# Uint8 weights: the subtraction of 128 moved from accumulating DMAs to VectorE, small tables on ScalarE's DMA queue, and the small product spread over the casts of x

### Which function is being tuned?

```python
def attn(u):                                   # u = layernorm(x)
    state = u @ W_b_rank @ W_b_state           # 2048 -> 64 -> 256
    state = apply_butterfly(state, A_factors)  # 8 levels of 2x2
    return state @ W_c_rank @ W_c_model + D_vec * u    # 256 -> 64 -> 2048
def ffn(h):                                    # h = layernorm(x)
    Wg = (gate_w - 128) * gate_scale[:, None]  # [8192, 2048], Wu the same
    Wd = (down_w - 128) * down_scale[:, None]  # [2048, 8192]
    return (silu(h @ Wg.T) * (h @ Wu.T)) @ Wd.T
x = x + attn(layernorm(x))
x = x + ffn(layernorm(x))
```

### What was edited?

The accumulating DMAs become plain ones that convert uint8 to bf16; VectorE subtracts 128 in place from each landed tile, and TensorE waits for that subtraction. The presets, on GpSimd and on VectorE, are gone, and a tile's next load waits for its last use alone. The five tables that the front stage needs first are issued on ScalarE's queue. The butterfly, the centring of `W_b_rank` and the small product are put between the casts of x and between the matmuls on them.

```diff
@@ gpsimd
-            g.dma_start(af_sb[:, :], af_d[0:1, :].to_broadcast([64, 32])).then_inc(af_in, 16)
-            g.dma_start(q0_sb[:, :], wbs_d[:, :]).then_inc(af_in, 16)
-            g.dma_start(wbr_f[:, :], wbr_d[:, :]).then_inc(wbr_in, 16)
-            g.dma_start(wcr_sb[:, :], wcr_d[:, :]).then_inc(att_in, 16)
-            g.dma_start(dv_sb[:, :], dv_d[:, :]).then_inc(att_in, 16)
...
-            for m in range(4):
-                g.memset(wgbuf[:, m * D:(m + 1) * D], -128.0)
-                g.memset(wubuf[:, m * D:(m + 1) * D], -128.0)
-            g.memset(wd_grp[:, :], -128.0)
-            g.drain().then_inc(wbuf_preset, 1)
-            g.wait_ge(wbuf_preset, 1)
             g.wait_ge(x_in[NX - 1], 16)
             for m in range(4):
-                g.dma_start(wgbuf[:, m * D:(m + 1) * D], wg_d[m, :, :],
-                            accum_op=ALU.add).then_inc(wg_in[m], 16)
...
+                g.dma_start(wgbuf[:, m * D:(m + 1) * D], wg_d[m, :, :]).then_inc(wg_in[m], 16)
...
             for gr in range(NG):
                 if gr > 0:
-                    g.wait_ge(wd_preset, gr)
+                    g.wait_ge(down_mm, 32 * gr)
...
                 for mp in range(8 * gr + 4, min(8 * gr + 12, MC)):
                     b = mp % 4
-                    g.wait_ge(wgu_preset, mp - 3)
+                    g.wait_ge(h_done, 2 * (mp - 3))
...
@@ tensor
-            t.wait_ge(ident_set, 1)
-            t.wait_ge(bfly, 16)
-            t.matmul(small[:, H:H + 64], q0_sb[:, 0:128], ident[0:64, 0:64], ...
             for k in range(KC):
                 t.wait_ge(x_cast, k + 1)
+                if k == 0:
+                    t.wait_ge(wbr_cent, 1)
+                if k == 8:
+                    t.wait_ge(ident_set, 1)
+                    t.wait_ge(bfly, 16)
+                    t.matmul(small[:, H:H + 64], q0_sb[:, 0:128], ident[0:64, 0:64], ...
+                if k == 11:
+                    t.wait_ge(att_in, 32)
+                    t.wait_ge(qt_cp, 1)
+                    t.matmul(small[0:64, 0:64], qt_sb[:, 0:64], wcr_sb[:, 0:64], ...
...
-                        t.wait_ge(wg_in[m % 4], 16 * (m // 4 + 1))
-                        t.wait_ge(wu_in[m % 4], 16 * (m // 4 + 1))
+                        t.wait_ge(wgu_cent, 2 * m + 2)
...
-                t.wait_ge(wd_in, 32 * (gr + 1))
+                t.wait_ge(wd_cent, GS * (gr + 1))
@@ scalar
+            s.dma_start(af_sb[:, :], af_d[0:1, :].to_broadcast([64, 32])).then_inc(af_in, 16)
+            s.dma_start(q0_sb[:, :], wbs_d[:, :]).then_inc(af_in, 16)
+            s.dma_start(wbr_f[:, :], wbr_d[:, :]).then_inc(wbr_in, 16)
+            s.dma_start(wcr_sb[:, :], wcr_d[:, :]).then_inc(att_in, 16)
+            s.dma_start(dv_sb[:, :], dv_d[:, :]).then_inc(att_in, 16)
             s.wait_ge(ones_set, 3)
@@ vector
-            v.memset(wbr_c[:, :], 0.0)
-            v.memset(negc[:, :], -128.0)
+            v.memset(wbr_c[:, :].rearrange("p (k r) -> p k r", r=128)[:, :, 64:128], 0.0)
...
+            def center_gu(mp):
+                b = (mp % 4) * D
+                v.wait_ge(wg_in[mp % 4], 16 * (mp // 4 + 1))
+                v.tensor_scalar_add(wgbuf[:, b:b + D], wgbuf[:, b:b + D],
+                                    -128.0).then_inc(wgu_cent, 1)
+                v.wait_ge(wu_in[mp % 4], 16 * (mp // 4 + 1))
+                v.tensor_scalar_add(wubuf[:, b:b + D], wubuf[:, b:b + D],
+                                    -128.0).then_inc(wgu_cent, 1)
+            def center_wd(gr, j):
+                v.wait_ge(wd_in, 32 * gr + 16 * (j // 4 + 1))
+                v.tensor_scalar_add(wd_grp[:, j * D:(j + 1) * D], wd_grp[:, j * D:(j + 1) * D],
+                                    -128.0).then_inc(wd_cent, 1)
             for k in range(KC):
                 v.wait_ge(x_in[k * NX // KC], 16)
                 v.tensor_copy(xlnk(k), xk(k)).then_inc(x_cast, 1)
+                if k in (0, 2, 4, 6):
+                    v.wait_ge(af_in, 32)
+                    butterfly(k)
+                    butterfly(k + 1)
                 if k == 1:
+                    v.wait_ge(wmean_mm, 1)
+                    v.scalar_tensor_tensor(wbr_c ...).then_inc(wbr_cent, 1)
+                if k == 9:
                     v.wait_ge(qt_mm, 1)
                     v.tensor_copy(qt_sb[:, :], small[:, H:H + 128]).then_inc(qt_cp, 1)
...
+                if k == 12:
                     v.wait_ge(g_mm, 1)
                     v.tensor_copy(g_sb[:, :], small[0:64, 0:64]).then_inc(g_cp, 1)
...
+            for mp in range(2):
+                center_gu(mp)
             v.wait_ge(ln2_mm, KC)
...
+            center_gu(2)
             for gr in range(NG):
-                if gr > 0:
-                    v.wait_ge(down_mm, 32 * gr)
-                    for j in range(2 * GS):
-                        v.tensor_max(wd_grp[:, j * (D // 2):(j + 1) * (D // 2)],
-                                     negc[:, :], negc[:, :])
-                    v.drain().then_inc(wd_preset, 1)
                 for i in range(2 * GS):
...
-                    if hh == 1 and ml < 6 and m + 4 < MC:
-                        preset_gu(m + 4)
+                    if hh == 1 and m + 3 < MC:
+                        center_gu(m + 3)
+                    if hh == 0 and ml >= 4:
+                        center_wd(gr, 2 * (ml - 4))
+                        center_wd(gr, 2 * (ml - 4) + 1)
```

More of the change, by code:

```diff
@@ L53, in build_nc @@
     wd_grp = sb("wd_grp", [128, GS * D], BF16)
-    negc = sb("negc", [128, D // 2], BF16)
     gs_sb = sb("gs_sb", [128, MC], F32)
@@ L104, in build_nc @@
     att_in = sem("att_in")
+    t3w_in = sem("t3w_in")
     scl_in = sem("scl_in")
@@ L109, in build_nc @@
     ident_set = sem("ident_set")
-    wbuf_preset = sem("wbuf_preset")
     ones_set = sem("ones_set")
@@ L144, in build_nc @@
     h_done = sem("h_done")
-    wgu_preset = sem("wgu_preset")
-    wd_preset = sem("wd_preset")
+    wgu_cent = sem("wgu_cent")
+    wd_cent = sem("wd_cent")
     down_mm = sem("down_mm")
@@ L185, in _ @@
         def _(g):
-            g.dma_start(af_sb[:, :], af_d[0:1, :].to_broadcast([64, 32])).then_inc(af_in, 16)
-            g.dma_start(q0_sb[:, :], wbs_d[:, :]).then_inc(af_in, 16)
-            g.dma_start(wbr_f[:, :], wbr_d[:, :]).then_inc(wbr_in, 16)
-            g.dma_start(wcr_sb[:, :], wcr_d[:, :]).then_inc(att_in, 16)
-            g.dma_start(dv_sb[:, :], dv_d[:, :]).then_inc(att_in, 16)
-            g.dma_start(t3w[0:64, :], wcm_d[:, :]).then_inc(att_in, 16)
-            g.dma_start(t3w[64:65, :], dvr_d[:, :]).then_inc(att_in, 16)
+            g.dma_start(t3w[0:64, :], wcm_d[:, :]).then_inc(t3w_in, 16)
+            g.dma_start(t3w[64:65, :], dvr_d[:, :]).then_inc(t3w_in, 16)
             g.dma_start(gs_sb[:, :], gsc_d[:, :]).then_inc(scl_in, 16)
@@ L199, in _ @@
                             fill=0.0).then_inc(ident_set, 1)
-            for m in range(4):
-                g.memset(wgbuf[:, m * D:(m + 1) * D], -128.0)
-                g.memset(wubuf[:, m * D:(m + 1) * D], -128.0)
-            g.memset(wd_grp[:, :], -128.0)
-            g.drain().then_inc(wbuf_preset, 1)
-            g.wait_ge(wbuf_preset, 1)
             g.wait_ge(x_in[NX - 1], 16)
             for m in range(4):
-                g.dma_start(wgbuf[:, m * D:(m + 1) * D], wg_d[m, :, :],
-                            accum_op=ALU.add).then_inc(wg_in[m], 16)
-                g.dma_start(wubuf[:, m * D:(m + 1) * D], wu_d[m, :, :],
-                            accum_op=ALU.add).then_inc(wu_in[m], 16)
+                g.dma_start(wgbuf[:, m * D:(m + 1) * D], wg_d[m, :, :]).then_inc(wg_in[m], 16)
+                g.dma_start(wubuf[:, m * D:(m + 1) * D], wu_d[m, :, :]).then_inc(wu_in[m], 16)
             wgv = wd_grp[:, :].rearrange("p (g h) -> p g h", h=D)
@@ L214, in _ @@
                 if gr > 0:
-                    g.wait_ge(wd_preset, gr)
+                    g.wait_ge(down_mm, 32 * gr)
                 wdv = wd_d[gr * GS:(gr + 1) * GS, :, :].rearrange("g p h -> p g h")
[L217 to L220, removed]
+                g.dma_start(wgv[:, 0:4, :], wdv[:, 0:4, :]).then_inc(wd_in, 16)
+                g.dma_start(wgv[:, 4:8, :], wdv[:, 4:8, :]).then_inc(wd_in, 16)
                 for mp in range(8 * gr + 4, min(8 * gr + 12, MC)):
                     b = mp % 4
-                    g.wait_ge(wgu_preset, mp - 3)
[L224 to L227, removed]
+                    g.wait_ge(h_done, 2 * (mp - 3))
+                    g.dma_start(wgbuf[:, b * D:(b + 1) * D], wg_d[mp, :, :]).then_inc(wg_in[b], 16)
+                    g.dma_start(wubuf[:, b * D:(b + 1) * D], wu_d[mp, :, :]).then_inc(wu_in[b], 16)
         @blk.tensor
@@ L256, in _ @@
                 t.wait_ge(x_cast, k + 1)
+                if k == 0:
[3 more added lines that the diff above has]
+                    t.wait_ge(bfly, 16)
+                    t.matmul(small[:, H:H + 64], q0_sb[:, 0:128], ident[0:64, 0:64],
+                             start=True, stop=True)
```

(40 more changed lines are left out.)

### What does the profiler show before the change?

The page is one execution under the profiler, slowest core; times in us unless marked ns, Lnnn a source line. Parts: engine busy times, 40 slices in busy tenths (PEclk is TensorE's granted clock), DMA queues, the critical chain, the costliest instruction groups (busy, mean ns, idle before and its releaser), DMA issues.

```text
span 1477.9 us, 15933 instructions; the slowest of 8 cores (1475.9 to 1477.9 us)
## 1 busy us (share of the span) xinstructions
PE 1401.7 (95%) x6442; PEld 634.4 (43%) x6442; DVE 608.9 (41%) x901; ACT 145.8 (10%) x190; POOL 166.8 (11%) x168
## 2 busy tenths in 40 slices
PE   1688999999999999999999999999999999999998
PEld 1333444444444444444444444444444444444443
DVE  7777323452155222552245222553245322552134
ACT  1372100000100010001000100000100010001000
POOL 9200110010000110011000100011000110011000
PEclk9999999999999999999999999999999999999999
DMA  8910441164221931255320841246320841236113
GB/s 254 205 24 0 86 84 31 29 138 91 57 57 19 181 60 37 48 114 114 57 57 1 176 81 29 57 90 128 69 57 0 172 86 29 58 65 135 29 71 157
DMA packets 31911, 119.47 MB, mean 81 GB/s; under 512 B 2864, under 2 KB 2912, under 8 KB 31840
## 3 DMA queue, kind: packets, MB, share of 16 engines
q0 software_dynamic: 27360, 101.68, 34.9%
q1 hardware_dynamic: 4480, 16.78, 3.1%
HBM read 60.00 MB, written 8.39 MB: 46 GB/s over the span
## 4 chain that ended last, share of the span: by engine, by line
PE 94%; DVE 4%; issue 1%; DMA 1%; ACT 0%; DVEq 0%; POOL 0%; ACTq 0%; POOLq 0%
PE bank L356 30%; PE bank L342 29%; PE bank L346 29%; DVE q_sb L430 2%; PE bank L321 1%; PE bank L325 1%; DMA q_sb<-wbs_d 1%; PE bank L302 1%; PE bank L259 1%; PE bank L304 1%; PE bank L262 1%; PE bank L306 1%; PE bank L268 0%; DVE h_sb L527 0%; PE bank L291 0%
## 5 line engine op out<-in xcount | busy, mean ns | idle before, releaser
L342 PE MATMUL bank<-xln,wgbuf 128*128 128x512 bf16 x1984 | 448.4, 379 | 10.3 <-DVE x_sb L538 8.5
L356 PE MATMUL bank<-h_sb,wd_grp 128*128 128x512 bf16 x2048 | 443.3, 379 | 8.6 <-DVE h_sb L527 8.6
L346 PE MATMUL bank<-xln,wubuf 128*128 128x512 bf16 x1984 | 448.5, 379 | 0.0
L527 DVE SCALAR_TENSOR_TENSOR h_sb<-bank,us_sb,sg_sb 128x512 bf16<-128x512 f32 x128 | 95.9, 751 | 605.6 <-PE bank L346 592.7
L356 PEld LDWEIGHTS bank<-h_sb,wd_grp 128*128 128x128 bf16 x2048 | 199.7, 98 | 252.2 <-issue 12.3
L342 PEld LDWEIGHTS bank<-xln,wgbuf 128*128 128x128 bf16 x1984 | 193.5, 98 | 246.3 <-issue 14.0
L346 PEld LDWEIGHTS bank<-xln,wubuf 128*128 128x128 bf16 x1984 | 194.0, 98 | 234.2
L538 DVE SCALAR_TENSOR_TENSOR x_sb<-bank,ds_sb,x_sb 128x512 f32<-128x512 f32 x256 | 191.0, 751 | 226.7 <-PE bank L356 226.7
L408 ACT ACTIVATE sg_sb<-bank,gs_sb 128x512 f32<-128x512 f32 x128 | 87.8, 687 | 1173.1 <-PE bank L342 1170.0
L224 POOL DMA_DIRECT2D wgbuf<-wg_d x60 | 51.7, 862 | 869.2 <-DVEq L511 869.2
L510 DVE TENSOR_TENSOR wubuf<-negc 128x1024 bf16<-128x1024 bf16 x120 | 77.2, 686 | 0.0
(11 more groups left out here) (79 smaller groups left out, 318.4 us busy)
## 6 DMA issues: line engine op xcount, KB each, us to landing
wgbuf<-wg_d POOLq DMA_DIRECT2D x64, 512.0 KB, 5.2
wubuf<-wu_d POOLq DMA_DIRECT2D x64, 512.0 KB, 7.3
wd_grp<-wd_d POOLq DMA_DIRECT2D x16, 2048.0 KB, 21.9
x_sb<-u_in SPq DMA_DIRECT2D x8, 1024.0 KB, 21.9
out_d<-x_sb SPq DMA_DIRECT2D x16, 512.0 KB, 2.7
wbr_f<-wbr_d POOLq DMA_DIRECT2D x1, 512.0 KB, 11.4
t3w<-wcm_d POOLq DMA_DIRECT2D x1, 256.0 KB, 12.8
q_sb<-wbs_d POOLq DMA_DIRECT2D x1, 64.0 KB, 9.0
```

The source lines that it names most:

```text
L342: mm = t.matmul(GB[i % 4], gate_w(m, k), xlnk(k, lo, hi), start=(k == 0), stop=(k == KC - 1))
L346: mm = t.matmul(UB[i % 4], up_w(m, k), xlnk(k, lo, hi), start=(k == 0), stop=(k == KC - 1))
L356: mm = t.matmul(DB[sl % 4], wd_grp[:, ml * D + c * 128:ml * D + (c + 1) * 128], h_sb[:, ml * T + hh * H:ml * T + (hh + 1) * H], start=(ml ...
L527: v.scalar_tensor_tensor(h_sb[:, ml * T + hh * H:ml * T + (hh + 1) * H], UB[i % 4], us_sb[:, m:m + 1], sg_sb[:, (i % 2) * H:(i % 2 + 1) * ...
```

### How long did it take before?

| | before |
|---|---|
| time, median of 3 runs | 1479.5 us (1479.27 to 1480.01) |
| the profiled execution: its time, and the span of its slowest core | 1479.48 us, 1477.9 us |
| granted TensorE clock, all cores | 0.995 |
| busy: TensorE, VectorE, ScalarE, GpSimd | 95%, 41%, 10%, 11% |
| chain that ended last: TensorE, VectorE | 94%, 4% |
| DMA busy share in 0 to 15, 15 to 25, 25 to 30, 30 to 36 us | 0.80, 0.99, 0.97, 0.61 |
| one cast of an x tile (L446) | 0.68 us |
| first matmul of gate and up (L321), from the chain | 124.04 us |
| an issue of a gate tile, of an up tile, of half a group of down weights to its landing (medians) | 5.2, 7.3, 21.9 us |
| TensorE waiting for VectorE's h (L356), for its additions to x (L342) | 8.6 us in 8 waits, 8.5 us in 7 |

### What did the forecast say?

TensorE was taken to bound the feed-forward groups, and GpSimd's memsets to hold up the front. About 24 us saved there, carried to the end, with 0 to 2 us for centring ahead of the second norm, gave 1456 us (1451 to 1462).

### Did it help?

Run time went down by 1.5%.

The changed kernel takes 1456.9 us against 1479.5 us before: ratio 0.985, 95% interval 0.9825 to 0.987, or 22.6 us less. The profiled execution took 1456.85 us, its slowest core has a span of 1455.2 us, and the granted TensorE clock is 0.993 to 0.995 on all cores. The predicted 1456 us lay 0.9 us off.

A forecast was written before the change was run, and what follows sets the result against it.

The forecast's parts named there:

- a wait on GpSimd: Front: VectorE's first two butterfly multiplications, 23.89 us, are held up by GpSimd's memsets, since they end together and later take half a microsecond.
- the start of the matmuls on x: Front: begins when W_b_rank is centred, 1.2 us of centring after its mean, near 23 us instead of 48.77.
- the end of their stage: Front: the stage of the matmuls on x ends near 48 us instead of 71.7.
- 24 us through to the end: Whole kernel: the 24 us gained at the end of the stage on x carry through to the end.
- the mean of W_b_rank: Front: ready at 14.40 plus 7.06, 21.5 us, ahead of the centring.
- VectorE's work there: Stage on x: 14 casts of 0.68 us, about 7.5 us of butterfly, 6.5 of diagonals and some waits, 25 us in all.
- The subtraction of 128: Ahead of the second norm: VectorE centres the first four gate and up tiles, costing 0 to 2 us.
- presets off the path: Feed-forward groups: the centring replaces presets of like length, off the path, done two blocks before a tile's use.
- The feared wait for a gate tile queued behind the down weights: Groups: VectorE waits, h comes late, TensorE stands 5 us in each of 7 groups, 35 us: 1490 us; slower 0.03.

### Why was the prediction right?

**The main cause, as shown.** The kernel gained 22.6 us because nine GpSimd memsets, 28 us at the start of the run, are gone. While they ran, VectorE's first multiplications of the butterfly took 23.89 us instead of 0.47, and everything behind them came late: the centring of W_b_rank, the small product, the matmuls on x (48.8 us instead of 25.0) and the gate matmuls (124.0 instead of 101.6). Runs show it from both sides. With the weights' part of the change alone (plain loads, subtraction on VectorE, no presets and no memsets) the kernel took 1455.2 us; the same kernel with only the memsets put back took 1478.7, against 1479.8 for the kernel before. And the changed kernel with only the memsets put back took 1468.9 us, its first cast of x lasting 25.30 us and ending 0.54 us after the last memset. That costs 12.1 us and not 22.6 for two reasons: with the product spread, only two of the butterfly's eight levels stand between the end of the hold-up and the centring, so that the matmuls on x follow it after 4.2 us instead of 13.6, and the memsets, no longer behind five table loads on GpSimd, end 2.7 us sooner (32.32 us against 35.06). The parts add up to the gain: 23.5 us from the memsets and about 1 from plain loads and the missing presets, less about 2 for the tables' new queue.

**Reading the hold-up off the old trace.** The prediction took VectorE's 23.89 us for a wait on GpSimd, from two signs: the operation ended with the last memset (35.21 and 35.06 us), and the same operation took half a microsecond later. That was right. The Trainium skill, SBUF — State Buffer, section "Who interferes with whom", has it that VectorE's casts and tensor-scalar operations may take a port pair shared with GpSimd, and that whichever engine starts first holds it for its whole instruction while the other waits. By that rule a cast would lose one memset, 1.84 us or 13.8 at most; the trace agrees that both kinds of operation wait (25.30 us for the cast, 23.89 us for the tensor-scalar), but here the loser waited through all the memsets that followed one another, not one.

**The size.** The prediction set the start of the matmuls on x near 23 us, the end of their stage near 48, and took 24 us through to the end; they were 25.0, 49 and 22.6. One term of the start was off: the mean of W_b_rank was priced at 21.5 us, the old trace's value, as if the table's new queue changed nothing. From ScalarE's queue W_b_rank came at 16.45 us instead of 14.40, and the mean at 23.5. With the tables put back on GpSimd's queue the matmuls on x began at 22.80 us and the kernel took 1454.7 us, so moving them cost about 2 us of the gain.

**What bounds the stage on x.** The prediction summed VectorE's work there to 25 us and let it set the end. Within 25.0 to 48.8 us, though, TensorE was busy throughout (23.80 of 23.80 us) and VectorE 21.57: TensorE set the pace. The row of this stretch (its length, then busy us and instructions of TensorE, its weight loads, VectorE, ScalarE and GpSimd, then granted clock, DMA share and GB/s):

```profile
25.00:48.80 23.80, 23.80 (x104) 10.38 (x104) 21.57 (x75) 12.70 (x12) 7.85 (x10) 1.00 0.88 306
```

That the end came out within 1 us is partly luck: the start was 2 us later than predicted, the stage 1 us shorter than its 25, and the two engines' sums lie near each other.

**The spreading.** The prediction gave no price of its own to putting the butterfly and the small product between the casts of x and the matmuls on it. It is worth little: with it undone the kernel took 1457.6 us against 1456.9, and with the tables on GpSimd's queue the two ways took 1455.2 and 1454.7. Differences of 0.8 and 0.5 us lie within the spread of the single runs (1454.9 to 1456.1 without it, 1454.3 to 1455.8 with it, on GpSimd's queue). Once nothing holds it up, the butterfly in one piece ends before the mean of W_b_rank is ready (20.65 and 21.8 us). Spread, the start comes 2.1 us sooner after the table's landing (8.55 instead of 10.65 us), but most of that is given back: from there to the first gate matmul the two kernels with it took 76.2 and 76.4 us (median of the cores), the two without it 74.4 and 75.1. About 1 us of this is the small products, which then run inside the stage on x (24.0 us, against 22.9 before the change); the rest is open.

**The subtraction of 128 and the groups.** The prediction priced it at 0 to 2 us ahead of the second norm. No cost shows there: four tiles took from 93.29 to 95.79 us, VectorE's next work came at 97.06, and its idle time there shrank from 3.68 to 1.27 us. In the feed-forward groups it replaced presets off the path, as forecast. From the first gate matmul to the end the kernel took 1353.6 us against 1353.9. The feared wait for a gate tile queued behind the down weights did not come: the subtraction waited 2.5 us for loads in the whole run. With plain loads and the subtraction, but the memsets kept and the front as before the change, the kernel took 1.1 us less than before it; about that much is due to them, and the interval allows none to 2.7 us.

### What carries over to other kernels?

An operation in the trace that lasts many times what its twins do may have been held up rather than slow: look for what ended at the same moment on another engine, here GpSimd. That GpSimd is idle at the start of a kernel does not make fills on it free: here VectorE's first cast or scaling stood until the last of them was done, 23.89 to 25.30 us. When a change has several parts, try each alone: here one part brought all of the gain, one changed next to nothing and one cost about 2 us.

### What did the runs show of the hardware?

VectorE did not get in between GpSimd's memsets. A cast that was ready at 7.56 us, during the second of nine memsets that were issued back to back, ended 0.54 us after the ninth; the stand lasted as long as the row of memsets, not one of them. In the three kernels with the memsets, on all eight cores, the held-up operation began at 7.4 to 11.3 us and ended 0.1 to 0.6 us after the last memset. ScalarE and TensorE were not held up: two of ScalarE's operations on x took 2.00 us and 32 matmuls 7.06 us with memsets and without.

A table of 512 KB landed later from ScalarE's queue than from GpSimd's, although it was issued half a microsecond sooner there (2.30 and 2.79 us). Over the eight cores of each run, TensorE's wait for it ended at 13.2 to 15.0 us in the four kernels that load it from GpSimd's queue, and at 15.4 to 17.7 us in the three that load it from ScalarE's. The changed kernel's issues and landings (KB each, median us to landing):

```profile
x_sb<-u_in SPq DMA_DIRECT2D x8, 1024.0 KB, 21.6
...
wbr_f<-wbr_d ACTq DMA_DIRECT2D x1, 512.0 KB, 13.9
...
t3w<-wcm_d POOLq DMA_DIRECT2D x1, 256.0 KB, 9.0
```

The Trainium skill, DMA: Bandwidth & Descriptors, section "Issuing engine by pattern", says that the queues of SyncE and ScalarE are generally faster than GpSimd's. The landing here is the other way round by 2 us, and the measurement decides. With the tables on ScalarE's queue, GpSimd issues t3w first, and it lands near 10.6 us (1.55 plus 9.0) where it came after W_b_rank before; whether it is this that delays W_b_rank, or the sharing with x, no run here separates.
